# Writing out the loop over the quads of heads in attention 0

## The diff under test

The loop's helper `a0_window` is gone. PE, ACT, DVE and POOL each walk the whole list of steps once in Python, so each step of each quad is an instruction of its own, and the quad, in the semaphore values waited for and in the slices of `val`, `v0` and `y_tok`, is a constant. Order and content of the steps on each engine are the same.

```diff
--- before.py
+++ after.py
@@ -1103,17 +1103,10 @@
 
         EARLY = -50
 
-        def a0_walk(eng, act_on, first, last, quad_of=lambda quad: quad):
+        def a0_walk(eng, act_on, first, last):
             for (at, quad, kind, *args), bank, before_it in a0_order:
                 if first <= at < last:
-                    act_on(eng, quad_of(quad), kind, args, bank, before_it and (quad_of(before_it[1]), *before_it[2:]))
-
-        def a0_window(eng, act_on, start):
-
-            a0_walk(eng, act_on, start, LAG)
-            with eng.Fori(0, QUADS - 1) as q:
-                a0_walk(eng, act_on, BLOCKS + LAG, 2 * BLOCKS + LAG, lambda quad: q + (quad - 1))
-            a0_walk(eng, act_on, 3 * BLOCKS + LAG, 5 * BLOCKS)
+                    act_on(eng, quad, kind, args, bank, before_it and (before_it[1], *before_it[2:]))
 
         MX_CREDIT = 1000
         MXS, SS = 160, 160
@@ -1382,7 +1375,7 @@
             for g in range(GROUPS):
                 a0_pe_project(pe, n, g, g == GROUPS - 1)
             pe.wait_ge(pj_step, 2 * GROUPS)
-            a0_window(pe, a0_pe_step, EARLY)
+            a0_walk(pe, a0_pe_step, EARLY, 5 * BLOCKS)
 
         def a0_act(act, n):
             if not begun("A0"):
@@ -1392,7 +1385,7 @@
                 a0_act_project(act, n, g, False)
             a0_walk(act, a0_act_step, -LAG, EARLY)
             a0_act_project(act, n, GROUPS - 1, True)
-            a0_window(act, a0_act_step, EARLY)
+            a0_walk(act, a0_act_step, EARLY, 5 * BLOCKS)
 
         def a0_dve(dve, n, xs):
             if not begun("A0"):
@@ -1400,7 +1393,7 @@
                 whole(start_dve(dve, n, *((x_done, (xs, xs, xs)) if n else (x_loaded, (16, 16, 16)))))
             for g in range(GROUPS):
                 a0_dve_project(dve, n, g, xs)
-            a0_window(dve, a0_dve_step, EARLY)
+            a0_walk(dve, a0_dve_step, EARLY, 5 * BLOCKS)
 
         def a0_pool(pool, n, xs):
 
@@ -1416,7 +1409,7 @@
             nc.gpsimd.memset(vq[:, :, 36:], 0.0).then_inc(stack_step, 1)
             for o, a, b, value in ((kstack, QUAD_KM, HR, zero), (kstack, QUAD_K, QUAD_KM, one), (qstack, QUAD_K, HR, zero)):
                 nc.gpsimd.tensor_scalar(flat(o)[:, :, a:b], cols(value[:], b - a), 1.0, 0.0, ALU.mult, ALU.add).then_inc(stack_step, 1)
-            a0_window(pool, a0_pool_step, -LAG)
+            a0_walk(pool, a0_pool_step, -LAG, 5 * BLOCKS)
```

## What the kernel has to compute

```python
x = x + 0.5 * _L0_ffn_ref(_layernorm(x), ...)
x = x + _L0_attn_ref(_layernorm(x), ...)        # attention 0
x = x + 0.5 * _L0_ffn_ref(_layernorm(x), ...)
x = x + 0.5 * _L1_ffn_ref(_layernorm(x), ...)
x = x + _L1_attn_ref(_layernorm(x), ...)
x = x + 0.5 * _L1_ffn_ref(_layernorm(x), ...)

def _L0_attn_ref(x, ...):
    ...
    q = jnp.concatenate([q_c, _apply_rope(q_e, cos, sin)], axis=-1)
    k = jnp.concatenate([k_c, _apply_rope(k_e, cos, sin)], axis=-1)
    scores = jnp.einsum('bhqd,bhkd->bhqk', q, k) * scale
    scores = jnp.where(causal[None, None], scores, -jnp.inf)
    att = jax.nn.softmax(scores, axis=-1)
    y = jnp.einsum('bhqk,bhkd->bhqd', att, v)
    ...
    return y @ Wc
```

## Where the time went without the edit

| | before |
|---|---|
| time, median of 3 runs | 1620.74 us (1618.34 to 1624.32) |
| profiled execution's own time | 1618.77 us |
| its span | 1617.0 us |
| mean granted TensorE clock | 0.959 |
| busy, share of the span | PE 91%, DVE 71%, ACT 60%, POOL 23% |
| chain that ended last, by engine | PE 68%, DVE 18%, ACT 6%, issue 6% |

### Profiler output for the unedited kernel

How to read it: one execution, slowest core, us unless ns; L and a number is a source line. 1 busy time by engine, 2 the same in 40 slices (tenths; PEclk the granted TensorE clock), 3 DMA queues, 4 the chain that set the end, 5 groups by cost and what they waited for, 6 DMA issues and landing times.

```text
span 1617.0 us, 25550 instructions
## 1 busy us (share of the span) xinstructions
PE 1465.1 (91%) x7612; PEld 1032.7 (64%) x7612; DVE 1140.1 (71%) x2429; ACT 965.1 (60%) x1647; POOL 374.1 (23%) x470
## 2 busy tenths in 40 slices
PE   4999996999999999999989999878988799878887
PEld 3787774555555555555557787666766588766666
DVE  6567776976766767677327778778787677867765
ACT  3678862166666666666768888644543355444454
POOL 7000003223132130310000002844443000034444
PEclk9999997999999999999989999989998799999999
DMA  6111100000000000000003111122221100022222
GB/s 190 37 40 53 40 27 1 1 1 2 1 3 1 1 3 1 1 1 1 1 28 125 47 52 40 66 79 78 104 80 59 39 13 19 28 79 80 104 79 79
DMA packets 23949, 68.08 MB, mean 42 GB/s; under 512 B 2592, under 2 KB 13088, under 8 KB 19552
## 3 DMA queue, kind: packets, MB, share of 16 engines
q1 hardware_dynamic: 23120, 66.67, 11.9%
q10 hardware_dynamic: 720, 0.04, 0.0%
HBM read 65.26 MB, written 1.44 MB: 41 GB/s over the span
## 4 chain that ended last, share of the span: by engine, by line
PE 68%; DVE 18%; ACT 6%; issue 6%; POOL 1%; DVEq 0%; DMA 0%; ACTq 0%; POOLq 0%
PE ps L457 12%; PE ps L458 11%; PE ps L459 11%; PE ps L1199 9%; PE ps L1177 9%; PE ps L1157 9%; DVE hs L936 3%; DVE mx L1307 2%; ACT hs_hi L880 2%; DVE xn L433 1%; PE ps L1574 1%; DVE hs_lo L912 1%; PE ps L1201 1%; PE ps L1179 1%; DVE nt L419 1%
## 5 line engine op out<-in xcount | busy, mean ns | idle before, releaser
L1307 DVE TENSOR_REDUCE mx<-ps 128x1 f32<-128x512 f32 (+3 forms) x640 | 352.5, 605 | 136.2 <-PE ps L1177 84.5
L1287 ACT ACTIVATE prob<-ps 128x512 f32<-128x512 f32 (+3 forms) x640 | 304.1, 535 | 152.4 <-PE ps L1199 75.4
L1177 PE MATMUL ps<-kT_m,qT_m 128*128 128x512 f32 (+3 forms) x640 | 231.2, 429 | 4.5 <-POOL qT_m L1365 1.9
L724 ACT ACTIVATE h<-ps,b1T 128x512 f32<-128x512 f32 x256 | 165.7, 682 | 74.6 <-PE ps L459 65.0
L735 DVE TENSOR_TENSOR h_lo<-h,h_hi 128x1024 fp32r<-128x1024 f32 x128 | 158.8, 1242 | 46.1 <-ACT h_hi L729 45.9
L1177 PEld LDWEIGHTS ps<-kT_m,qT_m 128*128 128x128 f32 x640 | 117.7, 197 | 111.6 <-DVE mx L1307 89.0
L912 DVE TENSOR_TENSOR hs_lo<-hs,hs_hi 128x512 fp32r<-128x512 f32 x136 | 121.3, 892 | 86.5 <-ACT hs_hi L880 85.5
L834 POOL TENSOR_TENSOR sgw<-sg,cwb1a 128x512 f32<-128x512 f32 x64 | 87.6, 1372 | 302.0 <-ACT sg L898 300.1
L1157 PE MATMUL ps<-prob,vq 128*32 128x512 f32 (+3 forms) x1280 | 149.9, 541 | 0.0
L880 ACT ACTIVATE hs_hi<-hs 128x512 fp32r<-128x512 f32 x136 | 85.7, 630 | 102.9 <-DVE hs L936 95.3
L729 ACT ACTIVATE h_hi<-h 128x1024 fp32r<-128x1024 f32 x128 | 135.8, 1061 | 6.3
(11 more groups left out here) (231 smaller groups left out, 2933.2 us busy)
## 6 DMA issues: line engine op xcount, KB each, us to landing
cwb<-cwd SPq DMA_DIRECT2D x32, 512.0 KB, 3.5
cwb1a<-cwd SPq DMA_DIRECT2D x16, 1024.0 KB, 4.7
cwb1b<-cwd SPq DMA_DIRECT2D x16, 1024.0 KB, 4.7
wraw<-in_W SPq DMA_DIRECT2D x16, 256.0 KB, 3.3
m1raw<-in_m SPq DMA_DIRECT2D x1, 3264.0 KB, 11.8
tabq<-in_rope SPq DMA_DIRECT2D x8, 256.0 KB, 3.1
tabk<-in_rope SPq DMA_DIRECT2D x4, 512.0 KB, 4.3
a0raw<-in_a0down SPq DMA_DIRECT2D x1, 1536.0 KB, 11.1
```

Source lines behind the costliest of these rows:

```text
L724: nc.scalar.activation(h[:, c, :], ps[:, c, :], ACT.Gelu, bias=b1T[:, e * CH + c:e * CH + c + 1]).then_inc(h_done, 1)
L1177: last = nc.tensor.matmul(o, qT_m[:, g % 2, hd, t * P:(t + 1) * P], kT_m[:, k0:k1], start=True, stop=not diag)
L1287: nc.scalar.activation(prob[:, (u % 2) * 4 + hd, jd * P:], ps[:, 4 + i % 3, jd * P:], ACT.Exp, scale=SCALE0).then_inc(exp0_done, 1)
L1307: nc.vector.tensor_reduce(out=mx0[:, g % 2, t, hd, c:c + 1], in_=ps[:, bank, 0:k1 - k0], axis=AX.X, op=ALU.max).then_inc(mx_done, 1)
```

## A guess before measuring

TensorE was taken to bound attention 0. Removing both jumps back was to save 6.8 us idle plus 3.8 us low clock, 10.6 us, less a little for other engines' waits: 1610.5 us, range 1604 to 1617.

## Measured

New time over old: 0.993, so faster.

| | before | after |
|---|---|---|
| time, median of 6 runs each | 1623.31 us (1618.34 to 1627.78) | 1611.52 us (1606.61 to 1617.78) |
| ratio, 95% interval | | 0.993 (0.9903 to 0.9957) |
| profiled execution's own time, span | 1618.77, 1617.0 us | 1611.88, 1610.1 us |
| mean granted TensorE clock | 0.959 | 0.963 |
| ScalarE table loads in attention 0 | 3 | 1 |

The changed kernel is 11.8 us faster by the medians, 7.0 to 15.8 us by the interval. The prediction was 1610.5 us.

What follows compares the result with a forecast made beforehand.

Steps and rivals of the forecast that it cites:

- TensorE bounds, and its own jump is what ends late: Attention 0: TensorE is busy nearly throughout each pass; its restart at the loop's head, not GpSimd's mask or copy, ends late.
- Idle time of 6.8 us given back: At attention 0's two jumps back TensorE idles 3.28 and 3.48 us; removing the jumps was to return 6.8 us.
- The clock, 3.8 us: Passes behind a gap run at a lower granted clock, 130.4 and 131.4 against 129.0 us; 1.4 + 2.4 = 3.8 us gained.
- The table load hidden beside the jump, and next to no cost elsewhere: At the loop's head ScalarE's table load hides beside TensorE's restart; only a little is lost to other engines' waits coming forward.
- Constants in place of register values: nothing: Inside attention 0's passes TensorE has no gap to fill, so constants for register values were put at nothing.
- About three times as many instructions to be brought in: In attention 0's straight code, about three times as many instructions have to be brought in once; no arithmetic or data movement added.
- The fear of straight code outrunning its supply: Rival: TensorE stops four times in former passes, 3.4 us plus 1.9 us low clock each; some 1631 us; slower, chance 0.04.

## Afterwards

### Why the prediction was right, with one term too large and one left out

The kernel became 11.8 us faster (ratio 0.993, 0.9903 to 0.9957), where 10.2 us were forecast. The main cause: at each of the loop's two jumps back TensorE, which is busy for nearly the whole of each pass (128.97 of 129.00 us in the first), stood still for 3.28 and 3.48 us until the code at the loop's far head was brought in, and then ran for some microseconds at a lower clock. Without the jumps, 8.5 us are gone between the first score product of steps `S` and the last product with the values (510.4 to 501.9 us); with TensorE's code alone written out 7.4 us of them went.

- **TensorE bounds, and its own jump is what ends late.** Right. With TensorE's code alone written out the kernel took 1613.06 us against 1623.99; with all but TensorE's written out it took 1628.22 us, and the gaps remained (7.3 us together). The masks and the copy on GpSimd that the profile names as releasers were an accident of time: with GpSimd's loop gone as well, the profile still named the copy. The argument that had served for it, that at the loop's exit the same product does not wait, held.
- **Idle time of 6.8 us given back.** Right: both gaps are gone, 6.76 us. The far target is the cause: with two jumps over a body of one wait put into the changed kernel at these places, TensorE idled for 0.23 and 0.28 us. In the trace TensorE's branch takes 3.39 and 3.61 us at the far jumps, 0.08 us at the loop's exit and 0.21 us at the near jumps. In the kernel before, a packet of instructions of about 16 KB runs on TensorE's instruction queue in each gap, and none at that place after. The Trainium skill (Runtime: NRT & Kernel Launch, Instruction fetch mechanics) says the same, that a taken branch whose target is outside the part at hand forces a fetch before execution goes on; the trace agrees, with idle times of 3.28 to 3.79 us on TensorE in four far jumps.
- **The clock, 3.8 us.** Too large, though the mechanism was right. Behind the gaps the granted clock dropped to the lower of its two levels, 1.2 of 2.4 GHz (0.50 from 453.4 to 456.7 us and from 587.2 to 590.0 us); after the change it stayed at 1.00 in all passes. The second pass went from 130.36 to 129.50 us and the third from 131.39 to 129.23, which is 3.0 us. The term had been taken against the first pass, 129.0 us, and the later ones do not quite reach that; why they take 0.3 to 0.6 us more is open.
- **The table load hidden beside the jump, and next to no cost elsewhere.** This step missed: some 0.4 us were set aside for waits of the other engines that come forward, and it was 1.3 us. The prediction saw that ScalarE's table load at the loop's head was hidden, and did not ask where it would go. It now comes after the first scores are ready, and TensorE waits 0.84 us for the first exponentials; the first pass takes 130.27 instead of 128.94 us. Of these 1.33 us, 1.12 are lost before the first product with the values; that the last 0.2 belong to it too is not shown. It happens once, so 6.76 + 3.02 - 1.33 = 8.45 us is the whole.
- **ScalarE's jump, not in the sum.** Its own jump, 2.1 us of idle time and 1.28 us of table load, lay beneath TensorE's. With TensorE alone written out it comes into view as waits of 1.6 and 1.4 us. Writing ScalarE's code out too gave back 2.1 us between the first and the last product with the values, and lost 1.1 us ahead of them to the later table load, 1.0 us net. It went with the change, so the sum did not suffer.
- **Constants in place of register values: nothing.** Right as far as can be seen. The kernel before ran 998 register operations on TensorE in its three passes, and its first pass was no longer for them: 128.94 us, against 129.50 and 129.23 us for the second and third pass with constants. No run separates them on TensorE from the jump: a variant with a loop of one pass was meant to, but its trace has one register operation in place of the 998.
- **About three times as many instructions to be brought in.** This reading missed, without harm to the sum. TensorE's instruction queue carried fewer packets of 16 KB after the change, 51 against 59: each pass of the loop brought its code in anew (8 or 9 packets, and 6 or 7 in straight code), and each jump one more in its gap.
- **The fear of straight code outrunning its supply** did not come true: TensorE is busy for 129.41 of 129.50 us of the second pass in straight code.

The 3.3 us between the 8.5 us traced in attention 0 and the 11.8 us by the medians are not located. The difference is within the interval (7.0 to 15.8 us), and the part of the execution outside that stretch varied by up to 4.5 us between the profiled executions of seven kernels. The traced execution of the kernel before, at 1618.77 us, was also 4.5 us faster than its median, and all traced gains are counted from it; the four other kernels without TensorE's far jumps gained 1.3 to 3.8 us more by their medians than by their traces too. So the time came out within 1.0 us of 1610.5 us partly by luck: 10.6 us had been summed where the trace shows 8.5, and the median of the kernel before had moved up from 1620.74 to 1623.31 us.

### What to carry to other kernels

Where the engine that bounds a kernel walks a long loop body, look at its timeline at the jump back and compare it with the entry from straight code and the exit: the same instruction with no gap there shows that the jump costs, whichever releaser the profile names. The price is paid per jump (here some 3.4 us of standing still and 1.5 us of low clock), so look first at the engine that bounds; writing out the loops of VectorE and GpSimd, which have slack, gave nothing that shows (496.6 against 496.5 us from the first to the last product with the values). A long loop body did not save the bringing in of code either: 59 packets with the loop, 51 without. When a loop goes, see also where ScalarE's table load goes, since it had been placed at the loop's head and now stands before its first use. And before a variant is read as a test, see in its trace that it still holds what it was to test, as the loop of one pass did not.

### What the runs showed of the hardware

- A jump back of TensorE over a whole pass (832 products) cost 3.28 to 3.79 us of idle time in four cases; over a body of one wait, with the loop's entry, 0.23 and 0.28 us. No distance between these two was tried. The branch at a near target took 0.21 us where taken and 0.08 us where not. The Trainium skill (Advanced Engine Details and Errata, Control Flow Timing) puts a compare-and-branch at about 108 ns; the trace has less than that for one not taken and about twice as much for one taken.
- On ScalarE the far jump left 2.13 to 2.18 us of idle time before its table load, less than on TensorE.
- Inside the passes, single idle times of 1.62 and 1.43 us on TensorE were followed by a clock of 1.00, those of 3.28 us and more by one of 0.50. This is no rule for the length of one gap: at the end of attention 0 in the kernel before, idle times of 0.81, 0.77 and 1.51 us came close together (before the products at 832.64, 834.04 and 836.17 us), and the clock was 0.50 from 835.7 us on.
